# Float32 products in place of split half-precision ones in the first layer of a two-layer transformer stack

## What was changed

The weights of layer 0 (but for the routed experts') stay float32, and the setup no longer splits them. Keys, values, queries, the router's logits, and the shared up and down products are single float32 products. PE takes the context as it is loaded, transposes the second normalised x in float32 instead of its halves, and takes the shared hidden units from the square; the splits of xt, xf and hid are gone. The halves of the context and of the rows that are sent to the experts are still made, for the later stretches. DVE sums the rotated queries, and a score takes two products instead of four. In layer 1, group 0's 24 gathers write to six buffers of their own (in `prob` and `mixed`), and DVE adds these to x; later groups still gather with addition, with one semaphore for two token tiles; x is loaded two groups ahead into six buffers instead of five. Removed with the rest are the signals of the halves and the helper for them.

```diff
-    undo = np.float32(SR / (SX * SW))
+    undo = np.float32(SR)
...
-        w0_hi, w0_lo = (sb(f"w0_{n}", [P, WCOLS[0]], F16, layer0) for n in ("hi", "lo"))
-        w_hi, w_lo = (w0_hi, w1_hi), (w0_lo, w1_lo)
+        w0 = sb("w0", [P, WCOLS[0]], to=layer0)
+        w_hi, w_lo = (None, w1_hi), (None, w1_lo)
...
-                    sp.dma_start(stage[:, s, :], weights0[:, s * n:(s + 1) * n]).then_inc(loaded[s], 16)
+                    sp.dma_start(w0[:, s * n:(s + 1) * n], weights0[:, s * n:(s + 1) * n]).then_inc(loaded[s], 16)
...
-                for s in range(STAGES):
-                    act.wait_ge(loaded[s], 16)
-                    nc.scalar.activation(w0_hi[:, s * n:(s + 1) * n], stage[:, s, :], ACT.Copy, scale=SW) \
-                      .then_inc(rounded, 1)
...
-                for s in range(STAGES):
-                    dve.wait_ge(rounded, s + 1)
-                    cols = slice(s * n, (s + 1) * n)
-                    nc.vector.scalar_tensor_tensor(out=w0_lo[:, cols], in0=stage[:, s, :], scalar=SW,
-                                                   in1=w0_hi[:, cols], op0=ALU.mult, op1=ALU.subtract) \
-                      .then_inc(split, 1)
...
                 def load_ctx(g):
                     if g > 0:
                         sp.wait_ge(ctx_low.sem, ctx_low.at(g - 1, 0))
+                        ringf.wait_full(sp, g - 1, "v1")
...
+                def weight0(name, start, n):
+                    at = WEIGHTS[name][1] + start
+                    if g == 0:
+                        for s in range(at // STAGE[0], (at + n - 1) // STAGE[0] + 1):
+                            pe.wait_ge(loaded[s], 16)
+                    return w0[:, at:at + n]
+
+                def project(s, m, src):
                     ringf.wait_free(pe, g, f"{s}{m}")
                     if s == "k":
-                        pe.wait_ge(ctx_low.sem, ctx_low.at(g, 0))
+                        pe.wait_ge(ctx_in, 16 * (g + 1))
                     else:
                         ringf.wait_read(pe, g, f"x{1}")
                         ringf.wait_read(pe, g, f"x{0}")
-                    product(pe, ringf.bank(f"{s}{m}")[:, :],
-                            [(weight(w_hi, f"w{s}0", dt * D + m * P, P), weight(w_lo, f"w{s}0", dt * D + m * P, P),
-                              a_hi[:, dt, :], a_lo[:, dt, :]) for dt in range(DT)]).then_inc(ringf.full, 1)
+                    for dt in range(DT):
+                        mm = pe.matmul(ringf.bank(f"{s}{m}")[:, :], weight0(f"w{s}0", dt * D + m * P, P), src[:, dt, :],
+                                       start=dt == 0, stop=dt == DT - 1)
+                    mm.then_inc(ringf.full, 1)
...
                     for half in range(2):
                         tt = 2 * n + half
-                        mm = product(pe, ringf.bank(f"v{n}")[:, half * D:(half + 1) * D],
-                                     [(ct_hi[:, dt, tt * P:(tt + 1) * P], ct_lo[:, dt, tt * P:(tt + 1) * P],
-                                       weight(w_hi, "wv0", dt * D, D), weight(w_lo, "wv0", dt * D, D))
-                                      for dt in range(DT)])
+                        for dt in range(DT):
+                            mm = pe.matmul(ringf.bank(f"v{n}")[:, half * D:(half + 1) * D],
+                                           ctx_t[:, dt, tt * P:(tt + 1) * P], weight0("wv0", dt * D, D),
+                                           start=dt == 0, stop=dt == DT - 1)
                     mm.then_inc(ringf.full, 1)
 
                 def scores(b):
 
                     ringm.wait_free(pe, g, f"s{b}")
                     pe.wait_ge(turned.sem, turned.at(g, 0))
-                    for m in range(2):
-                        ringf.wait_read(pe, g, f"q{m}")
+                    pe.wait_ge(summed.sem, summed.at(g, 0))
                     bank = ringm.bank(f"s{b}")
                     for kt in range(2):
                         keys = slice(b * SEQ + kt * P, b * SEQ + (kt + 1) * P)
                         queries = slice(b * SEQ + kt * P, (b + 1) * SEQ)
-                        for n in range(4):
-                            mm = pe.matmul(bank[:, kt * SEQ:SEQ + kt * P], rot["k"][:, n % 2, keys], rot["q"][:, n, queries],
-                                           start=n == 0, stop=n == 3)
+                        for n in range(2):
+                            mm = pe.matmul(bank[:, kt * SEQ:SEQ + kt * P], rot["k"][:, n, keys], rot["q"][:, n, queries],
+                                           start=n == 0, stop=n == 1)
                     mm.then_inc(ringm.full, 1)
 
                 def mix(b):
@@ -581,50 +574,37 @@
                                            start=kt == 0, stop=kt == qt)
                     mm.then_inc(ringm.full, 1)
 
-                def turn_f(n, part):
-                    if n == 0:
-                        pe.wait_ge(row_high.sem, row_high.at(g, 0))
-                    else:
-                        pe.wait_ge(row_low.sem, row_low.at(g, 0))
-                    ringm.wait_free(pe, g, part)
-                    bank = ringm.bank(part)[:, :].bitcast(F16)
-                    for dt in range(DT):
-                        for tt in range(TT):
-                            mm = pe.transpose(bank[:, dt * T + tt * P:dt * T + (tt + 1) * P],
-                                              x_row[g % 3][:, tt, n, dt * P:(dt + 1) * P], ident16[:, :])
-                    mm.then_inc(ringm.full, 1)
+                def turn_f(dt):
+                    pe.wait_ge(normed[1].sem, normed[1].at(g, 0))
+                    ringm.wait_free(pe, g, f"f{dt}")
+                    transposes(pe, ringm.bank(f"f{dt}"), xn[1], dt).then_inc(ringm.full, 1)
 
                 def logits():
-                    ringm.wait_read(pe, g, "f_hi")
-                    ringm.wait_read(pe, g, "f_lo")
+                    ringm.wait_read(pe, g, "f0")
+                    ringm.wait_read(pe, g, "f1")
                     ringm.wait_free(pe, g, "logits")
                     for tt in range(TT):
-                        cols = slice(tt * P, (tt + 1) * P)
-                        mm = product(pe, ringm.bank("logits")[:, tt * EXPERTS:(tt + 1) * EXPERTS],
-                                     [(xf_hi[:, dt, cols], xf_lo[:, dt, cols],
-                                       weight(w_hi, "gate", dt * EXPERTS, EXPERTS),
-                                       weight(w_lo, "gate", dt * EXPERTS, EXPERTS)) for dt in range(DT)])
+                        for dt in range(DT):
+                            mm = pe.matmul(ringm.bank("logits")[:, tt * EXPERTS:(tt + 1) * EXPERTS],
+                                           xf[:, dt, tt * P:(tt + 1) * P], weight0("gate", dt * EXPERTS, EXPERTS),
+                                           start=dt == 0, stop=dt == DT - 1)
                     mm.then_inc(ringm.full, 1)
 
                 def up(f):
-                    e = f
                     ringu.wait_free(pe, g, f"up{f}")
-                    product(pe, ringu.bank(f"up{f}")[:, :],
-                            [(weight(w_hi, "up", (e * DT + dt) * P, P), weight(w_lo, "up", (e * DT + dt) * P, P),
-                              xf_hi[:, dt, :], xf_lo[:, dt, :]) for dt in range(DT)]).then_inc(ringu.full, 1)
+                    for dt in range(DT):
+                        mm = pe.matmul(ringu.bank(f"up{f}")[:, :], weight0("up", (f * DT + dt) * P, P), xf[:, dt, :],
+                                       start=dt == 0, stop=dt == DT - 1)
+                    mm.then_inc(ringu.full, 1)
 
                 def down(f):
-                    e = f
                     if f == 0:
                         pe.wait_ge(x_done.sem, x_done.at(g, 0) - 1)
-                    pe.wait_ge(hid_lo_done.sem, hid_lo_done.at(g, f))
+                    pe.wait_ge(hid_done.sem, hid_done.at(g, f))
                     for tt in range(TT):
-                        hi, lo = (h[:, f % 2, tt * P:(tt + 1) * P] for h in (hid_hi, hid_lo))
-                        for n, (a, b) in enumerate(parts3(hi, lo, weight(w_hi, "down", e * D, D),
-                                                          weight(w_lo, "down", e * D, D))):
-                            mm = pe.matmul(acc[tt // 2][:, (tt % 2) * D:(tt % 2 + 1) * D], a, b,
-                                           start=f == 0 and n == 0 and tt % 2 == 0,
-                                           stop=f == SHARED - 1 and n == 2, skip_group_check=True)
+                        mm = pe.matmul(acc[tt // 2][:, (tt % 2) * D:(tt % 2 + 1) * D], hid[:, f % NH, tt * P:(tt + 1) * P],
+                                       weight0("down", f * D, D), start=f == 0 and tt % 2 == 0, stop=f == SHARED - 1,
+                                       skip_group_check=True)
                     mm.then_inc(down_done.sem, 1)
...
-                return ([(K_AT, project, "k", m, ct_hi, ct_lo) for m in range(2)]
+                return ([(K_AT, project, "k", m, ctx_t) for m in range(2)]
```

(130 more changed lines are left out.)

4 lines of the change are left out of this document (removed).

## The program it belongs to

```python
# layer 0, attention (no softmax)
qh = _xpos(q @ Wq, inverse_scale=False)
kh = _xpos(k @ Wk, inverse_scale=True)
vh = v @ Wv
scores = jnp.einsum('bld,bmd->blm', qh, kh) * mask[None, :, :]
return scores @ vh
...
# layer 0, 32 experts of 128, the best 6 per token, and 512 shared hidden units
topk_idx, topk_w = _router(x, gate_w, e_bias)
combine = jnp.zeros((T, N_EXPERTS), topk_w.dtype).at[jnp.arange(T)[:, None], topk_idx].add(topk_w)
h = _relu2(jnp.einsum('th,eih->tei', x, up_w))
h = h * combine[:, :, None]
moe_out = jnp.einsum('tei,ehi->th', h, down_w)
shared = _relu2(x @ shared_up_w.T) @ shared_down_w.T
return (moe_out + shared).reshape(B, S, H)
...
x = x + jnp.tanh(g_xattn[0]) * _L0_xattn_ref(_layernorm(x), ctx_1024, ctx_1024, ...)
x = x + jnp.tanh(g_ffn[0]) * _L0_ffn_ref(_layernorm(x), ...)
x = x + jnp.tanh(g_xattn[1]) * _L1_xattn_ref(_layernorm(x), ctx_1024, ctx_1024, ...)  # softmax, 16 heads
x = x + jnp.tanh(g_ffn[1]) * _L1_ffn_ref(_layernorm(x), ...)  # relu squared, then counts of spikes in 5 steps
```

## The kernel as it stood

| | |
|---|---|
| median of three | 1407.56 us (1402.67 to 1409.66) |
| profiled execution: its own time | 1410.44 us |
| its span | 1408.6 us |
| mean granted TensorE clock | 0.846 |
| busy in the span: PE, DVE, ACT, POOL | 73%, 63%, 49%, 42% |
| 200 to 250 us (layer 0): PE, DVE, ACT, POOL busy; clock | 39.9, 32.6, 21.8, 32.6 us of 50; 0.83 |
| 100 to 400 us (layer 0): PE busy; clock | 225 us of 300; 0.78 to 0.83 |
| 500 to 600 us (experts): PE busy; clock | 96.8 us of 100; 1.00 |
| 690 to 738 us (start of layer 1) | POOL gathers group 0's rows |

### Profiler output for the unedited kernel

The page is one execution under the profiler, slowest core; times in us unless marked ns, Lnnn a source line. Parts: engine busy times, 40 slices in busy tenths (PEclk is TensorE's granted clock), DMA queues, the critical chain, the costliest instruction groups (busy, mean ns, idle before and its releaser), DMA issues.

```text
span 1408.6 us, 25868 instructions
## 1 busy us (share of the span) xinstructions
PE 1031.4 (73%) x8815; PEld 708.7 (50%) x8815; DVE 881.3 (63%) x2026; ACT 695.1 (49%) x1204; POOL 596.9 (42%) x572
## 2 busy tenths in 40 slices
PE   2678768797633999999505456797978797878875
PEld 1455545565323898889302123454545555555553
DVE  3476575756762878877503545777777777777444
ACT  2244433443542788777301234565656565655742
POOL 1116656766773111111378778382838373000000
PEclk9888788887776999999755676999998989898977
DMA  7705524422335899999656465454555554121000
GB/s 276 271 31 212 189 85 176 161 107 91 118 123 192 311 317 332 324 304 309 183 69 126 71 124 96 102 102 111 98 117 96 107 104 92 36 60 47 25 24 15
DMA packets 126575, 201.84 MB, mean 143 GB/s; under 512 B 21488, under 2 KB 71280, under 8 KB 125936
## 3 DMA queue, kind: packets, MB, share of 16 engines
q1 hardware_dynamic: 89584, 146.68, 31.2%
q0 software_dynamic: 36864, 53.50, 18.1%
HBM read 102.86 MB, written 84.15 MB: 133 GB/s over the span
## 4 chain that ended last, share of the span: by engine, by line
PE 20%; DVE 10%; POOL 10%; issue 4%; DMA 3%; ACT 2%; SPq 1%; DVEq 1%; ACTq 0%; POOLq 0%
PE bank L357 10%; POOL x_tok L1856 9%; PE bank L1586 5%; DVE row_max L1751 3%; DVE spikes L1815 2%; PE bank L1542 2%; PE bank L1500 1%; DMA inverse<-den_mid 1%; SPq L1413 1%; PE bank L1523 1%; DMA x_tok<-ys,y_row 1%; DVE stats L1698 1%; ACT hid L1664 1%; DMA den_mid<-den_inv 1%; DVE xn_f L1794 1%
## 5 line engine op out<-in xcount | busy, mean ns | idle before, releaser
L1856 POOL DMA_INDIRECT x_tok<-ys,y_row x192 | 306.1, 1594 | 79.1 <-issue 56.7
L1751 DVE TENSOR_REDUCE row_max<-bank 128x2 f32<-128x512 f32 x256 | 164.5, 684 | 72.3 <-PE bank L1500 70.0
L1025 POOL DMA_INDIRECT xs<-w_hi,slot_row x144 | 148.0, 1028 | 76.4 <-issue 40.4
L1640 ACT ACTIVATE prob<-bank 128x512 f32<-128x512 f32 x256 | 137.7, 589 | 85.5 <-PE bank L1523 85.4
L1500 PE MATMUL bank<-k_stack,q_stack 48*128 48x256 f16 x512 | 56.9, 304 | 92.0 <-DVE row_max L1751 88.1
L357 PE MATMUL bank<-xf_hi,w_hi 128*128 128x256 f16 (+1 forms) x320 | 108.9, 340 | 20.1 <-DVE xf_lo L1800 12.1
L1278 POOL COPY row_share<-row_tile 128x2 f32 x128 | 35.7, 310 | 200.0 <-DMA row_tile<-xs 191.9
L1868 POOL TENSOR_TENSOR rstd_f<-var_eps_f,minus_half 128x2 f32<-128x2 f32 x16 | 14.3, 896 | 239.8 <-DVE var_eps_f L1703 239.8
L357 PE MATMUL bank<-xf_lo,w_hi 128*128 128x256 f16 (+1 forms) x320 | 109.2, 341 | 0.0
L357 PE MATMUL bank<-xf_hi,w_lo 128*128 128x256 f16 (+1 forms) x320 | 108.2, 338 | 0.0
L357 PE MATMUL bank<-xt_tile,w_routed 128*128 128x256 f16 x768 | 94.8, 273 | 0.0
(11 more groups left out here) (215 smaller groups left out, 2754.7 us busy)
## 6 DMA issues: line engine op xcount, KB each, us to landing
row_tile<-xs SPq DMA_DIRECT2D x128, 288.0 KB, 4.3
ys<-y_tile SPq DMA_DIRECT2D x128, 256.0 KB, 4.1
xs<-zeros SPq DMA_DIRECT2D x32, 288.0 KB, 4.5
w_routed<-in_weights_r SPq DMA_DIRECT2D x4, 2048.0 KB, 10.6
inverse<-den_mid SPq DMA_DIRECT2D x64, 128.0 KB
ctx_t<-in_ctx SPq DMA_DIRECT2D x8, 512.0 KB
ct_mid<-ct SPq DMA_DIRECT2D x8, 512.0 KB
ct<-ct_mid SPq DMA_DIRECT2D x8, 512.0 KB, 3.6
```

The costliest lines, as they stand in the source:

```text
L1025: nc.gpsimd.indirect_dma_start(xs[:, :], bass.IndirectOffsetOnAxis(slot_row[p][:, tt, k:k + 1], axis=0), x_whole[g % 3][:, tt, :], None) \
L1640: nc.scalar.activation(prob[:, h % NPR, :, :], seconds.bank((n, h))[:, :], ACT.Exp, scale=float(HD) ** -0.5).then_inc(seconds.reader((n, h ...
L1751: V.tensor_reduce(row_max[n % PAIR][:, :, m, j], firsts.bank((n, 2 * j + m))[:, :].rearrange("p (q k) -> p q k", q=2), AX_X, ALU.max).then ...
L1856: nc.gpsimd.indirect_dma_start(x_tok[g % NXT][:, tt, :], None, ys[:, :], bass.IndirectOffsetOnAxis(y_row[:, g * TT + tt, k:k + 1], axis=0) ...
```

## Expected

Layer 0 was taken as bound by in-order queues waiting for each other, with PE three quarters busy; layer 1's start by POOL's gather chain. Savings 5 + 12 + 14 = 31 us gave 1377, taken as 1380 us; range 1350 to 1412 us.

## Timing with the edit

The edit saved 3.9% of the run time.

The changed kernel takes 1354.67 us (median of ten, 1347.49 to 1359.28) against 1409.86 us for the kernel before over the same number of runs; the ratio is 0.9608, with a 95% interval of 0.9579 to 0.9637. That is 55 us less; the forecast was 1380 us, 27.5 us less than the 1407.56 us it started from. The profiled execution took 1354.02 us, its span is 1351.8 us.

A forecast was written before the change was run, and what follows sets the result against it.

The forecast's parts named there:

- The start: Ahead of the first context load: the weights' splitting goes away, 5 us less.
- Turns of layer 0: Layer 0's turns of about 43 us: 1 to 2 us shorter each, 12 us in all.
- 4.5 us of float32 work: PE in layer 0: float32 products add about 7 us per group, halved scores return 2.5; net about 4.5 us a turn.
- The price of a float32 product: On PE, per 256 columns: two pieces, 0.43 us in all, against 0.32 us for three half-precision products.
- waits for halves of 53.7 us in 300: PE in layer 0's 300 us window: waits of 34.7 us for xt_lo, 10.4 and 8.6 for hid_lo and split row, go.
- Half the score products: PE in layer 0: halving the scores gives back 2.5 us per group at full clock.
- Load taken off DVE and ACT: Layer 0's turn: DVE loses 4 us and regains 1.4 us for the queries' sum; ACT loses 3 us.
- Layer 1: First gather on POOL's chain: plain gathers save 13 us, late additions cost 3; about 14 us reach the end.
- The other side: Layer 0's eight turns grow 6 us at 0.83 clock, waits move, plain gathers cost as adding ones: 1446 us; slower 0.11.

## Review

### Why the prediction was right in direction and half the size

**The main cause of the outcome.** Of the 55 us, 39 to 45 us are layer 0's and 10 to 16 us layer 1's. Layer 0's part is there because PE no longer waits for a pass that DVE made behind other work: the low half of the transposed, normalised x. DVE read it from the PSUM bank that PE wanted next, so the banks came free only when DVE's in-order queue got there. With this one wait put back alone into the changed kernel, beside passes for halves that nobody else waited for, the kernel took 1406.8 us; with the same passes made and nobody waiting for them, 1359.2 us. So this wait is worth 47.6 us, of the 65.7 us that all the waits for halves cost together (1424.9 us). The float32 arithmetic is not the cause. With three half-precision products in place of each float32 one, and no low half on PE's way, the kernel took 1347.2 us.

**The start, forecast at 5 us.** Without the splitting of the weights the first load of the context was expected earlier. It goes out at 10.8 instead of 16.1 us. Right.

**Turns of layer 0, forecast 1 to 2 us shorter, 12 us in all.** This is the term of the sum that was mis-sized. They became 4.4 us shorter (41.8 to 37.4 us), 31 us over the seven between the first and the last group, and the first group, which passes through several of them, came 16.4 us earlier, of which 5 are the start; the last group gave 4 us back, 3 of them because its scatters stood behind those of the group before it in a fuller queue of POOL. Layer 0 as a whole gave 43 us, where 5 + 12 were forecast.

Two things failed in the step. First, the forecast added 4.5 us of float32 work, priced at full clock, to a turn whose old work it left at the old clock of 0.82. PE's busy time per turn rose from 31.8 us (152.4 / 200 x 41.8) to 34.0 us, by 2.2 only, while the granted clock rose to 0.94. The added work itself was not smaller than forecast: busy time times clock, a rough estimate of the work at full clock, went from 26.0 to 32.0 us a turn. The price of a float32 product, 0.43 against 0.32 us per 256 columns, was right. The Trainium skill has four passes through the array for true float32 (FP8 and Floating Point Precision, section TensorE Precision Notes); the trace agrees, 0.43 us against 0.108 us for one half-precision product.

Second, the waits were read right but not carried to their end. The forecast named waits for halves of 53.7 us in 300, which is 7.7 us in a turn of 43, and PE's idle time fell by 6.6 us a turn (10.0 to 3.4 us); the rest, about 1 us, came back as waits for other releasers. With 2.2 us more work that makes 4.4; with 4.5 it would have been 2. The forecast took 1 to 2 and gave no sum for it.

**A wait costs twice.** Putting the one wait for the low half of x back lengthened the turn by 5.2 us (38.4 to 43.6), of which 3.1 us are idle time of PE (4.4 to 7.5) and 2.1 us the same work at a lower clock (34.0 to 36.1 us busy; the granted clock 0.95 to 0.87). The Trainium skill says that the throttled clock is the default and that activity releases it (TensorE: Matmul & The Clock Gate, section Part 1); these runs agree, with PE's work unchanged between the two.

**Half the score products, forecast to give back 2.5 us a turn.** It gave nothing. With four products per score and no sum on DVE, turns took 36.5 instead of 37.4 us and the kernel 1349.5 us, within the noise of 1354.7. The work that PE is spared is paid on DVE with 1.3 us a group, and PE ran its extra work at a clock of 0.99. Besides, little was left to gain: POOL's scatters, with the gaps between them, took up 184 of 200 us in the changed kernel, and where they took up 194, with the half-precision products, the turn was 35.5 us with PE idle for 8.0 us of it. That a term is work taken off the busiest engine does not make it time.

**Load taken off DVE and ACT.** The forecast listed it without a price of its own. With the passes for the halves of x and of the hidden units made but not waited for, a turn takes 1.0 us more.

**Layer 1, forecast at 14 us.** Right, as far as the runs can tell. A plain gather takes 0.95 us where an adding one takes 1.54, the load is no longer waited for, and the two late additions take 2.5 us. From the experts' last transposes to the first moments, the stretch fell by 16.7 us. With only the layer 1 part of the change undone the kernel took 1370.7 us, 16 us more by the medians and 9.6 us by the spans of the profiles; some of the lead is lost again in later turns, and how much of the 14 us reaches the end the runs leave open between these two numbers.

**The other side.** The forecast's strongest way to a slower kernel was that PE's float32 time is paid in full and the waits stay. Such a kernel was run: single float32 products, with the halves made and waited for as before, took 1424.9 us, 1% more than the kernel before. Its turns grew by 2.7 us, not by 6. The mechanism is real, and the change escapes it because the waits went with the halves.

What stays open: the one wait was not taken out of the kernel before alone. The runs show that it suffices to undo layer 0's gain, and that half-precision products do not stand in the gain's way; a kernel with all three products and the x bank freed early was not tried.

### What to carry to other kernels

When an operand is prepared in two passes by two engines, ask which of them frees the buffer, and what stands ahead of it in its queue. Here two passes of 0.64 us cost 5 us a turn, since they stood behind 5 us of unrelated work; letting the first reader free the bank was worth more here than the arithmetic around it. A forecast of a change that removes waits on PE should not leave the rest of PE's work at the clock of the stretch that is changed. A dense stretch of the same kernel gives the upper bound (1.00 in the experts' stretch); here layer 0 came to 0.94. And once the wait is gone, look which queue is full next: here it is POOL's, within 2 us a turn.

### What was not expected of the hardware

More work for PE did not lengthen the turns. From 181.9 to 190.5 us busy of 200, the granted clock rose from 0.94 to 0.99, and the turn fell from 37.4 to 36.5 us. The clock was not a matter of busy time alone: with half-precision products 155.2 us busy of 200 came with 0.89, in the kernel before 152.4 us with 0.82. What makes this difference the runs do not show. Each of these figures is of one profiled execution.

A float32 product of only 32 columns is dear: from the first of the sixteen instructions for the router's logits (eight products) to the next product PE needs 1.77 us, against 0.64 us for the twenty-four half-precision ones before.
